# Storing tiles 0, 1 and 2 of a whitening kernel in two parts each

## The chip, the cores and the metric

The kernel runs on one core of a Trainium2 chip. The metric is the device time of one execution in microseconds, as the median of several runs. Times inside the kernel are counted from the start of the profiled span.

## What is computed

The input `x` is 32 pictures of 256 channels of 56 x 56 pixels, float32 (102.8 MB). The channels fall into 16 groups of 16. Each group is whitened with the inverse Cholesky factor of its covariance over all pictures, and then a gate per picture and channel is added:

```
xn   = x - mean over pictures and pixels
T    = xn as (16 groups, 16 channels, all samples)
cov  = (1 - 0.001) * T T' / N + 0.001 * I        # per group, 16 x 16
y    = inverse(cholesky(cov)) T                  # per group
g    = relu6(bn(w_fuse relu6(w_guide mean_pixels(y))))
out  = y + g[picture, channel]
```

The statistics need the whole of `x`, so `x` is read twice: once for the covariances, and once more to be whitened, except for 32 channels that stay on chip from the first reading.

## The kernel before

**Statistics.** Until about 270 us the kernel streams `x` through on-chip chunks, splits every value into two fp16 parts (ACT and DVE) and accumulates the covariances on PE. The last 32 channels stay in `chunks`. From about 272 to 285 us, DVE factors the 16 matrices and PE builds the weights. Meanwhile SP has already loaded tiles 0 to 7 for the second pass, as far as their buffer came free.

**Second pass.** The other 224 channels of 32 pictures make 56 tiles of 128 partitions x 3136 float32 (12,544 bytes a row, 1.606 MB a tile). Tile n lives in buffer n % 8 (`TS = 8`) and is worked in place. PE multiplies it in 7 pieces of 448 columns (`PIECES`, `PW`; line 839) into four PSUM banks in turn (`TB = 4`). Counted over all tiles, the even pieces are taken back into the tile with the bias added by ACT (line 468) and the odd ones by DVE (line 738). So ACT has four pieces of tile 0 (0, 2, 4 and 6) and three of tile 1 (8, 10 and 12), and so on in turn.

**Stores and loads.** ACT issues the store of a tile on its own DMA queue when both engines have taken all pieces (`store_tile`, line 475). The landing of the store counts `tile_stored` of the buffer up by 16. SP waits for that count (`stored(n)`, line 318) and issues the load of tile n + 8 into the same buffer (`load_tile`, line 368, from the loop at line 375). SP's queue is in order, so load 9 stands behind load 8. The 16 DMA engines serve the queues of SP and ACT together; in the page, q1 is SP's queue and q10 is ACT's.

**The kept channels.** From tile 4 on, PE also turns and whitens one "quad" of pixels of the 32 kept channels after each tile (lines 901 and 914), which ACT copies (line 484) and DVE takes (line 745). When the last quad is taken, SP issues the eight stores of the kept channels (line 382), behind all loads. The order on each engine is that of the code.

Of the kernel before, what the change touches and what calls it, by code (L numbers as in the profile page):

```python
# [32 lines left out]
def whiten_and_gate(nc, x, w_guide, w_fuse, bn_gamma, bn_beta, bn_mean, bn_var, out):  # L33
    B, C, H, W_ = x.shape
    HW = H * W_
# [31 lines left out]
    TS = 8  # L67
    PIECES = 7
    PW = HW // PIECES
    TB = 4  # L70
    QUAD0 = 4
    WARM = 58
    PX = 8
# [5 lines left out]
    assert HALVES == 2 and JB % 4 == 0 and T % TS == 0 and PAIR * Q == P and TYPES * PAIR == REST  # L79
    assert XS * CH * J == TS * HW and JB * P == TS * HW and PX * GS == P and QUADS * 2 == PS and QUAD0 + QUADS < T  # L80

    x_pix = x.rearrange("b c h w -> b c (h w)")
    out_pix = out.rearrange("b c h w -> b c (h w)")
# [3 lines left out]
    def kind_of(n):  # L87

        return 0 if n < TA else 1 + (n - TA) % TYPES

    def channels_of(dram, n):

        if n < TA:
            return dram[n, 0:P, :]
        t, u = (n - TA) % TYPES, (n - TA) // TYPES
        return dram[u * Q:(u + 1) * Q, P + t * PAIR:P + (t + 1) * PAIR, :].rearrange("b c f -> c b f")

    with ExitStack() as ctx:
# [3 lines left out]
        def sem(name):  # L102
            return ctx.enter_context(nc.semaphore(name))
# [13 lines left out]
        tile_at = tiles[:, :].rearrange("p (s f) -> p s f", s=TS)  # L117
# [156 lines left out]
        act_taken = sem("act_taken")  # L274
        dve_taken = sem("dve_taken")
        tile_stored = [sem(f"tile_stored{s}") for s in range(TS)]
# [29 lines left out]
        def even_pieces(n):  # L306

            return (n * PIECES + 1) // 2

        def odd_pieces(n):  # L310

            return n * PIECES // 2
# [4 lines left out]

        def stored(n):

            return 16 * (n // TS + 1)  # L320

        def tile_bias(n):

            if n < TA:
                return bias[:, 0, n:n + 1]
            return mixed_bias[:, (n - TA) % TYPES, (n - TA) // TYPES:(n - TA) // TYPES + 1]
# [8 lines left out]
        def _(sp):  # L335
# [39 lines left out]
            for n in range(T - TS):  # L375
                sp.wait_ge(tile_stored[n % TS], stored(n))
                load_tile(n + TS)
# [6 lines left out]
            for n in range(T - TS, T):  # L384
                sp.wait_ge(tile_stored[n % TS], stored(n))
# [14 lines left out]
        def _(act):  # L400
# [57 lines left out]
            act.wait_ge(pivots_ready, 1)  # L458
            nc.scalar.activation(root, pivots, ACT.Sqrt).then_inc(root_ready, 1)

            def take_tile(n):
                if n == TA:
                    act.wait_ge(mixed_ready, 1)
                for k in range(PIECES):
                    piece = n * PIECES + k
                    if piece % 2 == 0:
                        act.wait_ge(piece_ready, piece + 1)
                        nc.scalar.activation(tile_at[:, n % TS, k * PW:(k + 1) * PW], ps[:, piece % TB, 0:PW],  # L468
                                             ACT.Identity, bias=tile_bias(n)).then_inc(act_taken, 1)

            def store_tile(n):

                act.wait_ge(act_taken, even_pieces(n + 1))
                act.wait_ge(dve_taken, odd_pieces(n + 1))
                act.dma_start(channels_of(out_pix, n), tile_at[:, n % TS, :]).then_inc(tile_stored[n % TS], 16)

            def copy_quad(j):

                act.wait_ge(quad_turned, j + 1)
                if j == 0:  # L480
                    act.wait_ge(mixed_ready, 1)
                if j >= 2:
                    act.wait_ge(quad_whitened, j - 1)
                nc.scalar.activation(turned[j % 2].rearrange("p n m -> p (n m)"), ps[:, TURN[j % 2], :],  # L484
                                     ACT.Copy).then_inc(quad_copied, 1)

            act.wait_ge(bias_ready, 1)
            for n in range(T):
                take_tile(n)
                if QUAD0 <= n < QUAD0 + QUADS:  # L490
                    copy_quad(n - QUAD0)
                store_tile(n)

        @block.vector
        def _(dve):
# [223 lines left out]
            def take_kept_bias():  # L719

                dve.wait_ge(bias_turned, 1)
                step(nc.vector.tensor_copy(kept_bias[:, :, :].rearrange("p h c -> p (h c)"), at_kept_bias),
                     nc.vector.tensor_tensor(paired.rearrange("p (n q) -> p n q", q=Q),
                                             at_mixed_bias.rearrange("p (n q) -> p n q", q=Q),
                                             same_lane[:, :].unsqueeze(1).to_broadcast([P, TYPES * B // Q, Q]),
                                             ALU.mult))
                dve.sem_inc(kept_bias_ready, 1)
                step(nc.vector.tensor_reduce(mixed_bias.rearrange("p t u -> p (t u)"),
                                             paired.rearrange("p (n q) -> p n q", q=Q), AX.X, ALU.add))
                dve.sem_inc(mixed_ready, 1)  # L730

            def take_tile(n):

                for k in range(PIECES):
                    piece = n * PIECES + k
                    if piece % 2 == 1:
                        dve.wait_ge(piece_ready, piece + 1)
                        nc.vector.tensor_scalar(tile_at[:, n % TS, k * PW:(k + 1) * PW], ps[:, piece % TB, 0:PW],  # L738
                                                tile_bias(n), None, ALU.add).then_inc(dve_taken, 1)

            def take_quad(j):

                dve.wait_ge(quad_whitened, j + 1)
                for g in range(HALVES):
                    nc.vector.tensor_tensor(  # L745
                        kept_spots[:, g, :, j * 2:(j + 1) * 2].rearrange("p (c w) n -> p c w n", w=PX),
                        ps[:, WHITE[j % 2], g * 2 * P:(g + 1) * 2 * P].rearrange("p (n c w) -> p c w n", n=2, w=PX),
                        kept_bias[:, g, :].unsqueeze(2).unsqueeze(3).to_broadcast([P, GS, PX, 2]),
                        ALU.add).then_inc(quad_taken, 1)

            for n in range(T):
# [3 lines left out]
                if n == 3:  # L755
                    take_kept_bias()
                if QUAD0 < n <= QUAD0 + QUADS:
                    take_quad(n - QUAD0 - 1)

        @block.tensor  # L760
        def _(pe):
# [69 lines left out]
            def whiten_pieces(n, k0, k1):  # L831
                for k in range(k0, k1):
                    piece = n * PIECES + k

                    if piece >= TB and piece % 2 == 0:
                        pe.wait_ge(act_taken, piece // 2 + 1 - TB // 2)
                    elif piece >= TB:
                        pe.wait_ge(dve_taken, piece // 2 + 1 - TB // 2)
                    nc.tensor.matmul(ps[:, piece % TB, 0:PW], tile_weights[kind_of(n)],  # L839
# [44 lines left out]
            def spread_kept_bias():  # L884

                pe.wait_ge(bias_rows_ready, 2)
                nc.tensor.matmul(at_kept_bias, bias_rows.rearrange("p b q -> p (b q)"),
                                 ident[:, P - HALVES * GS:P], start=True, stop=True)
                for t in range(TYPES):
                    last = nc.tensor.matmul(at_mixed_bias[:, t * B:(t + 1) * B],  # L890
                                            pick_mixed[:, t * PAIR:(t + 1) * PAIR, :].rearrange("p c q -> p (c q)"),
                                            bias[:, 1, :], start=True, stop=True)
                last.then_inc(bias_turned, 1)

            def turn_quad(j):

                if j >= 2:
                    pe.wait_ge(quad_copied, j - 1)
                for g in range(HALVES):
                    for n in range(2):  # L900
                        last = nc.tensor.transpose(ps[:, TURN[j % 2], (g * 2 + n) * P:(g * 2 + n + 1) * P],  # L901
                                                   kept_spots[:, g, :, j * 2 + n], ident[:, :])
                last.then_inc(quad_turned, 1)
# [15 lines left out]
            for n in range(T):  # L919
# [4 lines left out]
                if n == 3:  # L924
                    spread_kept_bias()
                if QUAD0 <= n < QUAD0 + QUADS:
                    turn_quad(n - QUAD0)
# [25 lines left out]
```

## Time and profile before

| what | value |
|---|---|
| median of 3 runs | 727.68 us (727.22 to 728.96) |
| the profiled execution | 727.93 us |
| its span | 726.1 us |
| PE busy | 581.2 us, 80% |
| DVE busy | 423.0 us, 58% |
| ACT busy | 384.4 us, 53% |
| DMA | 296.00 MB, mean 408 GB/s over the span |
| one tile store, from issue to landing | 33.0 us median, 56 stores |
| one tile load, from issue to landing | 13.0 us median, 56 loads |

The 1.8 us between span and execution lie outside what the profile shows. "DMA share" is the mean busy share of the 16 DMA engines in a stretch. A packet counts in the slice in which it starts, with its whole duration, so a share can pass 1, most of all where packets wait. GB/s counts the bytes of the packets that start in the stretch. In the rows of a timeline, ACTq and SPq are the queues on which ACT and SP issue transfers. The number there is how long the issuing instruction took, not the transfer.

### The profile page before, as it was taken

The page shows a single profiled execution, that of the slowest core. Times are in us where ns is not written, and L with a number is a line of the kernel's source. Part 1 is how long each engine was busy: PE and PEld are TensorE (multiplying, and loading weights), DVE is VectorE, ACT ScalarE, POOL GpSimd, SP SyncE. Part 2 cuts the span into 40 slices and gives each one's busy share as a digit, 9 for nine tenths or more (in the row PEclk, how much of TensorE's full clock was granted, in tenths as well). Part 3 has the DMA queues.
Part 4 walks back from the last instruction along what each step waited for, and adds up shares of the span by engine and source line. Part 5 has one row for each costly group of instructions (what it writes and reads, how often), then busy time and mean ns, then how long its engine had stood idle before and what let it go on. Part 6 is the DMA issues. An engine that isn't in the chain of part 4 may idle for free.

```text
span 726.1 us, 12382 instructions
## 1 busy us (share of the span) xinstructions
PE 581.2 (80%) x4721; PEld 425.6 (59%) x4721; DVE 423.0 (58%) x506; ACT 384.4 (53%) x852; POOL 0.7 (0%) x6
## 2 busy tenths in 40 slices
PE   0487687878677989999999999999899999898200
PEld 0477677878677988556566656665555555554000
DVE  5888989999889986544444444444434444343100
ACT  5888888889889960444444444443333333332100
POOL 0000000000000000000000000000000000000000
PEclk9999999999999999999999999999999999999755
DMA  8999999999999999699999999999999999999997
GB/s 333 410 407 408 410 409 410 409 410 410 410 410 390 373 405 382 228 420 429 429 429 428 430 428 430 429 427 430 429 431 427 429 429 431 429 430 426 431 406 286
DMA packets 63758, 296.00 MB, mean 408 GB/s; under 512 B 6312, under 2 KB 16624, under 8 KB 49392
## 3 DMA queue, kind: packets, MB, share of 16 engines
q1 hardware_dynamic: 55296, 205.54, 70.4%
q10 hardware_dynamic: 8432, 90.05, 29.2%
q8 instruction: 19, 0.31, 0.2%
q14 instruction: 11, 0.09, 0.0%
HBM read 192.81 MB, written 102.76 MB: 407 GB/s over the span
## 4 chain that ended last, share of the span: by engine, by line
PE 35%; DMA 27%; SPq 23%; issue 3%; DVE 2%; ACT 2%; ACTq 0%; DVEq 0%
PE ps L839 26%; SPq L339 19%; DMA out_dram<-tiles 17%; DMA tiles<-in_x_dram 5%; DMA chunks<-in_x_dram 5%; SPq L363 4%; PE ps L914 3%; PE ps L901 2%; PE ps L829 2%; PE ps L777 2%; DVE tiles L563 1%; ACT tiles L434 1%; ACT tiles L419 1%; ACT tiles L439 0%; DVE tiles L572 0%
## 5 line engine op out<-in xcount | busy, mean ns | idle before, releaser
L777 PE MATMUL ps<-tiles 128*128 128x128 f16 x3136 | 191.3, 227 | 66.0 <-DVE tiles L563 64.6
L777 PEld LDWEIGHTS ps<-tiles 128*128 128x128 f16 x3136 | 188.7, 102 | 69.3 <-issue 68.3
L563 DVE TENSOR_TENSOR tiles<-chunks,tiles 128x3136 f16<-128x3136 f32 x56 | 191.7, 3423 | 21.1 <-ACT tiles L419 20.9
L419 ACT ACTIVATE tiles<-chunks 128x784 f16<-128x784 f32 x224 | 189.1, 846 | 25.7 <-DMA chunks<-in_x_dram 19.2
L839 PE MATMUL ps<-tiles,weights 128*128 128x448 f32 x448 | 174.1, 540 | 0.0
L839 PE MATMUL ps<-tiles,small 128*128 128x448 f32 x336 | 132.6, 546 | 17.5 <-DMA tiles<-in_x_dram 17.5
L468 ACT ACTIVATE tiles<-ps,bias 128x448 f32<-128x448 f32 x112 | 70.9, 634 | 118.5 <-PE ps L839 110.8
L839 PEld LDWEIGHTS ps<-tiles,weights 128*128 128x128 f32 x448 | 82.7, 190 | 71.5 <-issue 70.8
L738 DVE TENSOR_SCALAR tiles<-ps,bias 128x448 f32<-128x448 f32 x112 | 76.6, 684 | 78.5 <-PE ps L839 78.5
L468 ACT ACTIVATE tiles<-ps,small 128x448 f32<-128x448 f32 x84 | 53.3, 634 | 109.1 <-PE ps L839 109.1
L839 PEld LDWEIGHTS ps<-tiles,small 128*128 128x128 f32 x336 | 61.9, 190 | 76.0 <-issue 53.5
L738 DVE TENSOR_SCALAR tiles<-ps,small 128x448 f32<-128x448 f32 x84 | 57.5, 684 | 82.6 <-PE ps L839 82.6
L745 DVE TENSOR_TENSOR chunks<-ps,kept_bias 128x256 f32<-128x256 f32 x98 | 37.1, 420 | 50.5 <-PE ps L914 50.5
L914 PE MATMUL ps<-spread_pixels,small 128*128 128x128 f32 x392 | 51.8, 275 | 0.0
L914 PEld LDWEIGHTS ps<-spread_pixels,small 128*128 128x128 f32 x392 | 48.2, 193 | 0.4 <-issue 0.4
L419 ACT ACTIVATION_READ_ACCUMULATOR tiles<-chunks x224 | 41.8, 187 | 0.0
L901 PEld LDWEIGHTS ps<-ident,chunks 128*128 128x128 f32 x196 | 30.7, 200 | 18.0 <-issue 18.0
L484 ACT ACTIVATE small<-ps 128x512 f32<-128x512 f32 x49 | 29.1, 593 | 13.9 <-PE ps L901 13.9
L434 ACT ACTIVATE tiles<-chunks 128x392 f16<-128x392 f32 (+1 forms) x64 | 30.8, 483 | 1.9 <-DMA chunks<-in_x_dram 1.9
L572 DVE TENSOR_TENSOR tiles<-chunks,tiles 128x1568 f16<-128x1568 f32 (+2 forms) x20 | 28.8, 1463 | 3.5 <-ACT tiles L434 3.5
L901 PE MATMUL ps<-ident,chunks 128*128 128x128 f32 x196 | 30.7, 279 | 0.0
L829 PE MATMUL ps<-ident 128*128 128x128 f32 x120 | 13.9, 277 | 0.0
(114 smaller groups left out, 88.9 us busy)
## 6 DMA issues: line engine op xcount, KB each, us to landing
chunks<-in_x_dram SPq DMA_DIRECT2D x248, 392.0 KB, 11.8
tiles<-in_x_dram SPq DMA_DIRECT2D x56, 1568.0 KB, 13.0
out_dram<-tiles ACTq DMA_DIRECT2D x56, 1568.0 KB, 33.0
out_dram<-chunks SPq DMA_DIRECT2D x8, 1568.0 KB, 26.4
chunks<-in_x_dram SPq DMA_DIRECT2D x4, 464.0 KB, 9.3
chunks<-in_x_dram SPq DMA_DIRECT2D x4, 320.0 KB, 6.5
small<-in_L_conv_w_guide_dram ACTq DMA_DIRECT2D x1, 64.0 KB
small<-in_L_conv_w_fuse_dram ACTq DMA_DIRECT2D x1, 64.0 KB
```

Of the source, the lines that this page charges most:

```text
L339: sp.dma_start(chunk_at[q:P:Q, slot, u * LO_C:(u + 1) * LO_C], x_quarter[q][:, bass.ds(first_channel + u * LO_C, LO_C), :]).then_inc(x_lan ...
L419: nc.scalar.activation(hi[s][:, c], chunk_kw[:, slot, c % CH], ACT.Identity, accum_out=sums[:, bass.ds(i * (2 * GS) + (s * GS + c), 1)]).t ...
L434: nc.scalar.activation(hi[g][:, c, k0:k1], kept_kw[:, g, c, k0:k1], ACT.Identity, accum_out=accumulated(g, e)[:, c:c + 1]).then_inc(hi_rea ...
L468: nc.scalar.activation(tile_at[:, n % TS, k * PW:(k + 1) * PW], ps[:, piece % TB, 0:PW], ACT.Identity, bias=tile_bias(n)).then_inc(act_tak ...
L484: nc.scalar.activation(turned[j % 2].rearrange("p n m -> p (n m)"), ps[:, TURN[j % 2], :], ACT.Copy).then_inc(quad_copied, 1)
L563: nc.vector.tensor_tensor(lo[s][:, c:c + LO_C], chunk_kw[:, slot, u * LO_C:(u + 1) * LO_C], hi[s][:, c:c + LO_C], ALU.subtract).then_inc(l ...
L738: nc.vector.tensor_scalar(tile_at[:, n % TS, k * PW:(k + 1) * PW], ps[:, piece % TB, 0:PW], tile_bias(n), None, ALU.add).then_inc(dve_take ...
L745: nc.vector.tensor_tensor(kept_spots[:, g, :, j * 2:(j + 1) * 2].rearrange("p (c w) n -> p c w n", w=PX), ps[:, WHITE[j % 2], g * 2 * P:(g ...
L777: last = nc.tensor.matmul(cov[s], parts[:, s, k, :], parts[:, s, k, :], start=(k == 0), stop=(k == JB - 1))
L839: nc.tensor.matmul(ps[:, piece % TB, 0:PW], tile_weights[kind_of(n)], tile_at[:, n % TS, k * PW:(k + 1) * PW], start=True, stop=True).then ...
L901: last = nc.tensor.transpose(ps[:, TURN[j % 2], (g * 2 + n) * P:(g * 2 + n + 1) * P], kept_spots[:, g, :, j * 2 + n], ident[:, :])
L914: last = nc.tensor.matmul(ps[:, WHITE[j % 2], (g * 2 + n) * P:(g * 2 + n + 1) * P], turned[j % 2][:, g * 2 + n, :], spread_pixels[:, g, :] ...
```

## The change

Tiles 0, 1 and 2 (`HALVED = 3`) are stored in two parts, both from ACT's queue. The left part is pieces 0 to 3 (`CUT = 4`): 1792 columns, 7,168 bytes a row, 0.918 MB. `store_left` issues it inside `take_tile`, after ACT's piece with k = 2 or 3, and waits until DVE too has taken its pieces up to k = 3. The right part is pieces 4 to 6: 1344 columns, 5,376 bytes a row, 0.688 MB. It is issued by `store_tile`, where the whole tile was issued before. Each part counts `tile_stored` of its buffer up by 16, so `stored(n)` for buffers 0, 1 and 2 is 16 higher, and the load into such a buffer waits for both parts. Tiles 3 to 55 are stored whole as before.

```diff
+    HALVED = 3
+    CUT = 4
...
         def stored(n):
 
-            return 16 * (n // TS + 1)
+            return 16 * (n // TS + 1 + (1 if n % TS < HALVED else 0))
...
+            def store_left(n):
+                act.wait_ge(act_taken, (n * PIECES + CUT + 1) // 2)
+                act.wait_ge(dve_taken, (n * PIECES + CUT) // 2)
+                act.dma_start(channels_of(out_pix[:, :, 0:CUT * PW], n),
+                              tile_at[:, n % TS, 0:CUT * PW]).then_inc(tile_stored[n % TS], 16)
+
             def take_tile(n):
...
+                        if n < HALVED and CUT - 2 <= k < CUT:
+                            store_left(n)
...
-                act.dma_start(channels_of(out_pix, n), tile_at[:, n % TS, :]).then_inc(tile_stored[n % TS], 16)
+                f = CUT * PW if n < HALVED else 0
+                act.dma_start(channels_of(out_pix[:, :, f:HW], n), tile_at[:, n % TS, f:HW]
+                              ).then_inc(tile_stored[n % TS], 16)
```

On ACT, tiles 0 to 3 stand like this before (L468 takes a piece, L475 issues a store):

```order
L468 ACTIVATE tiles<-ps,bias 128x448 [waits piece_ready,bias_ready]
L468 ACTIVATE tiles<-ps,bias 128x448 [waits piece_ready] x3
L475 DMA out_dram<-tiles 128x3136 [waits dve_taken,act_taken]
L468 ACTIVATE tiles<-ps,bias 128x448 [waits piece_ready] x3
L475 DMA out_dram<-tiles 128x3136 [waits dve_taken,act_taken]
L468 ACTIVATE tiles<-ps,bias 128x448 [waits piece_ready] x4
L475 DMA out_dram<-tiles 128x3136 [waits dve_taken,act_taken]
```

And now (L476 takes a piece, L466 issues a left part, L486 a right part or, from tile 3 on, a whole tile):

```order
L476 ACTIVATE tiles<-ps,bias 128x448 [waits piece_ready,bias_ready]
L476 ACTIVATE tiles<-ps,bias 128x448 [waits piece_ready]
L466 DMA out_dram<-tiles 128x1792 [waits dve_taken,act_taken]
L476 ACTIVATE tiles<-ps,bias 128x448 [waits piece_ready] x2
L486 DMA out_dram<-tiles 128x1344 [waits dve_taken,act_taken]
L476 ACTIVATE tiles<-ps,bias 128x448 [waits piece_ready] x2
L466 DMA out_dram<-tiles 128x1792 [waits dve_taken,act_taken]
L476 ACTIVATE tiles<-ps,bias 128x448 [waits piece_ready]
L486 DMA out_dram<-tiles 128x1344 [waits dve_taken,act_taken]
L476 ACTIVATE tiles<-ps,bias 128x448 [waits piece_ready] x2
L466 DMA out_dram<-tiles 128x1792 [waits dve_taken,act_taken]
L476 ACTIVATE tiles<-ps,bias 128x448 [waits piece_ready] x2
```

A left part now stands after ACT's second piece of each of the three tiles, with the rest of ACT's pieces behind it; the right part stands where the whole store stood.

## Rows read from the trace of the kernel before

**Rows 1.** The page's part 2: the span in 40 equal slices.
```profile
DMA  8999999999999999699999999999999999999997
GB/s 333 410 407 408 410 409 410 409 410 410 410 410 390 373 405 382 228 420 429 429 429 428 430 428 430 429 427 430 429 431 427 429 429 431 429 430 426 431 406 286
```

**Rows 2.** Windows, by stage: stretch, length, five engines' busy time, PEclk, DMA share, GB/s.
```profile
272.00:285.00 13.00, 13.00 (x118) 12.97 (x117) 11.40 (x51) 1.17 (x8) 0.00 (x0) 1.00 1.01 424
...
290.00:295.00 5.00, 5.00 (x17) 2.73 (x17) 2.50 (x5) 2.39 (x4) 0.00 (x0) 1.00 0.00 0
...
320.00:360.00 40.00, 40.00 (x158) 24.33 (x157) 19.17 (x34) 16.58 (x27) 0.00 (x0) 1.00 1.01 428
...
400.00:500.00 100.00, 100.00 (x393) 60.66 (x393) 47.57 (x83) 41.81 (x68) 0.00 (x0) 1.00 1.01 429
...
600.00:680.00 80.00, 67.23 (x245) 38.79 (x243) 31.43 (x54) 26.66 (x44) 0.00 (x0) 1.00 1.01 429
```

**Rows 3.** The chain that ended last, its final third: start, us, what.
```profile
495.73 40.69 DMA out_dram<-tiles
536.43 12.31 DMA tiles<-in_x_dram
```

**Rows 4.** Windows of one microsecond, from the first store on; columns as in rows 2.
```profile
295.00:296.00 1.00, 1.00 (x4) 0.53 (x3) 0.68 (x1) 0.13 (x2) 0.00 (x0) 1.00 0.21 88
...
299.00:300.00 1.00, 1.00 (x4) 0.54 (x3) 0.33 (x1) 0.55 (x1) 0.00 (x0) 1.00 0.48 201
300.00:301.00 1.00, 1.00 (x5) 0.44 (x4) 0.35 (x1) 0.14 (x1) 0.00 (x0) 1.00 0.00 0
301.00:302.00 1.00, 1.00 (x4) 0.54 (x3) 0.68 (x1) 0.57 (x2) 0.00 (x0) 1.00 1.21 151
302.00:303.00 1.00, 1.00 (x4) 0.53 (x3) 0.33 (x1) 0.56 (x1) 0.00 (x0) 1.00 0.59 151
303.00:304.00 1.00, 1.00 (x5) 0.44 (x4) 0.35 (x1) 0.58 (x1) 0.00 (x0) 1.00 0.92 351
...
314.00:315.00 1.00, 1.00 (x4) 0.46 (x3) 0.18 (x2) 0.63 (x1) 0.00 (x0) 1.00 0.97 326
315.00:316.00 1.00, 1.00 (x4) 0.57 (x3) 0.53 (x1) 0.41 (x1) 0.00 (x0) 1.00 1.09 389
316.00:317.00 1.00, 1.00 (x4) 0.49 (x3) 0.65 (x1) 0.23 (x1) 0.00 (x0) 1.00 0.88 364
```

**Rows 5.** Timeline of ACT: start, us, what it does, idle time before and its releaser.
```profile
292.90 0.64 ACT L468 ACTIVATE tiles<-ps,bias 128x448 f32<-128x448 f32 x1 [0.78 <-PE ps L839]
...
295.07 0.39 ACTq L475 DMA_DIRECT2D out_dram<-tiles  x1
...
297.41 0.63 ACT L468 ACTIVATE tiles<-ps,bias 128x448 f32<-128x448 f32 x1 [0.87 <-PE ps L839]
...
300.44 0.37 ACTq L475 DMA_DIRECT2D out_dram<-tiles  x1
...
311.71 0.34 ACTq L475 DMA_DIRECT2D out_dram<-tiles  x1
```

**Rows 6.** Timeline of DVE: its pieces 3, 13 and 17.
```profile
292.15 0.68 DVE L738 TENSOR_SCALAR tiles<-ps,bias 128x448 f32<-128x448 f32 x1 [0.50 <-PE ps L839]
...
299.67 0.69 DVE L738 TENSOR_SCALAR tiles<-ps,bias 128x448 f32<-128x448 f32 x1 [0.82 <-PE ps L839]
...
302.67 0.68 DVE L738 TENSOR_SCALAR tiles<-ps,bias 128x448 f32<-128x448 f32 x1 [0.82 <-PE ps L839]
```

**Rows 7.** Timeline, SP's queue: the issues of loads 8 and 9.
```profile
300.26 0.33 SPq L368 DMA_DIRECT2D tiles<-in_x_dram  x1
...
311.06 0.33 SPq L368 DMA_DIRECT2D tiles<-in_x_dram  x1
```

**Rows 8.** Windows of one microsecond near the end, when only stores are left; columns as in rows 2.
```profile
716.00:717.00 1.00, 0.00 (x0) 0.00 (x0) 0.00 (x0) 0.00 (x0) 0.00 (x0) 0.50 1.04 405
723.00:724.00 1.00, 0.00 (x0) 0.00 (x0) 0.00 (x0) 0.00 (x0) 0.00 (x0) 0.50 0.06 25
```

## The prediction

> **What bounds the kernel now.** I read the slices first. In the DMA row, nearly every slice holds an 8 or a 9, and there is one visible dent, in slice 17, where the rate falls to 228 GB/s [rows 1]. The stages say what lies around it. From 320 us on the DMA share is 1.01 in each stage, at 428 or 429 GB/s, and it does not matter that PE is busy all the time until 500 us and only 67.23 of 80 us after 600 [rows 2]. So in the second pass the DMA engines are the limit, and PE only uses up a lead of eight loaded tiles. The end of the chain agrees: a store of 40.69 us, most of it time in the queue, then the load that waits for that store [rows 3]. When a resource works without a pause up to the end, its end is its work plus the time it stood idle before. Hence I looked for idle time of the DMA engines, and there is one place. Between 290 and 295 us the share is 0.00 [rows 2], since tiles 0 to 7 are loaded and nothing can be stored yet. The first store moves 88 KB before 296, so it began to flow at about 295.8 [rows 4]; it was issued at 295.07 [rows 5], that is 0.73 us earlier. A second hole follows. Tile 0 has flowed out a little before 300, load 8 is issued at 300.26 [rows 7], nothing moves from 300 to 301, and the load then starts slowly, with 151, 151 and 351 KB in three microseconds [rows 4]. After that the engines are full.
>
> **The change, part by part.**
>
> *First store.* Store 0 waited for piece 6. The left part waits for pieces 0 to 3. ACT has taken 0 and 2 by then; DVE takes piece 3 from 292.15 to 292.83 [rows 6]. From the end of a DVE piece to the issue that waits for it there are 0.08 us: piece 13 ends at 299.67 + 0.69 = 300.36, and store 1 goes at 300.44 [rows 5, 6]. So the left part is issued at 292.91, and 295.07 - 292.91 = **2.16 us** of idle time go. It flows from 293.64 for 0.918 MB / 0.429 = 2.14 us, to 295.78. The right part is issued at 295.07 as the whole was, and would flow from 295.80, so it joins on with no gap. All of tile 0 is then out 2.14 us earlier.
>
> *Load 8 and the second hole.* Load 8 waits for both parts and moves with them: 300.26 - 2.14 = 298.12. What comes from ACT at that moment is no longer store 1 at 300.44 but its left part, after ACT's piece 10, which ends at 297.41 + 0.63 = 298.04 [rows 5]; issued at 298.07, say. The silent part of the hole therefore stays as long as it was, because both transfers still need their 0.7 us or more from issue to flow. The slow start of the load need not stay. From 301 to 304 it left 3 x 429 - (151 + 151 + 351) = 634 KB unmoved, 1.48 us at 429 GB/s [rows 2, 4]. Now 0.918 MB of store lie beside it. Store 1 was issued as close behind load 8 as 0.18 us, and did not help, as the 151s show; I take that to be because the load was ahead of it. The nearest row for a load that starts with stores queued from the first moment is load 9, issued at 311.06 [rows 7] behind store 2: it shows 326, 389 and 364 KB, which is 208 KB or 0.48 us unmoved [rows 4]. So the slow start gives back between 0 and 1.48 us, and I take 1.48 - 0.48 = **1.00 us**, by load 9.
>
> *Shorter rows.* A tile's rows go out as 7,168 and 5,376 bytes in place of 12,544. No row of the trace has these sizes. The nearest are the stores of the kept channels, with 3,136 bytes (784 values), at 405 GB/s [rows 8] against 429. For 1.606 MB that is 3.97 in place of 3.74 us, 0.22 us for three more packets a row, so 0.07 for one more, and about **0.2 us** for three tiles. Bounds: 0, and 3 x 0.22 = 0.7 us if the parts ran at the kept stores' rate. A gain is excluded here, since each row needs one more packet.
>
> *ACT's queue.* Three more issues of 0.34 to 0.39 us [rows 5], and a wait for DVE. Behind left part 0 stand ACT's pieces 4 and 6. Piece 4 started at 292.90 [rows 5]; now the issue runs from 292.91 to 293.30, so it starts 0.4 us late and ends at 293.9. PE wants its bank for piece 8, four pieces of 0.75 us after piece 4 (ACT's pieces are 1.5 us apart), at about 295.1. That leaves 1.2 us. For left part 1 nothing is late: DVE's piece 9 came before ACT's piece 10, and the issue fits into the 0.87 us for which ACT waits [rows 5]. Left part 2 waits for DVE's piece 17, to 302.67 + 0.68 = 303.35 [rows 6], and delays the next piece by some 0.3 us, with the same slack. Cost: nothing, covered by ACT's idle time. If the cover were gone, 0.4 us would be added to a store's issue. SP keeps its order and gets no instruction more; POOL and PE are untouched.
>
> *Does the gain reach the end?* It would be lost if the DMA engines ran out of work later on, because PE does not make its tiles sooner. The tight place is store 3, still issued at 311.71 [rows 5], so flowing from 312.4. Before that, three stores and loads 8 and 9 can flow: 5 x 3.74 = 18.7 us of work from 293.64, plus a hole of about 1.5, plus 0.5 and 0.2, end at 314.5. Load 9 waits for store 1, which is out by about 307, so it is there in time. That leaves 2 us of cover. Later PE's tiles come faster than the 7.5 us that a store and a load take together, so the cover grows. At the end the last engine alone still works at 723 us, share 0.06 or one of sixteen [rows 8]. It had the same holes, and moves with the rest.
>
> *Sum.* 2.16 + 1.00 - 0.2 = 2.96, say 2.9 us. Against the profiled execution: 727.93 - 2.9 = 725.0. That execution lies 0.25 us above the median of 727.68, so I predict **724.8 us**. With the bounds, the gain is 2.16 + 1.48 = 3.6 at best (724.1) and 2.16 - 0.7 = 1.5 at worst (726.2). A measurement can tell about 0.3% from no change, here 2.2 us, so the line for faster is 725.5.
>
> **The rivals.**
>
> *The slow start stays.* If load 8 gets ahead of left part 1, even by little, the engines wait for its first reads as they do now. For it: the two issues are only 0.05 us apart, and store 1 was of no use at 0.18 us behind. Against it: a left part in front flows at full rate at once, as store 0 did. Gain 2.16 - 0.2 = 1.96, so 725.7: just inside no change.
>
> *The supply gives out.* If load 9 is late, store 3 at 311.71 is too late as well, and the engines stand idle between. Each microsecond there is lost in full; at 1.5 us the gain is 1.4 and the time 726.3. Against it are the 2 us of cover above. If all the gain were lost in this way or another, the time would be 727.7.
>
> *Each part pays its own start.* This one ends slower. The trace shows what a start costs when nothing flows beside it: from load 8's issue to the flow some 0.75 us, and before that the landing of store 0, in all about 1.5 us without data between 299 and 301 [rows 4]. If each of the three added transfers stopped the engines for such a time, 4.5 us would be added, and with 0.2 for the rows 727.68 + 4.7 - 2.16 = 730.2. It decides from about 0.7 us a part, where the gain is gone, and gives slower by 0.3% from 1.4. Against it: while loads queue behind one another, from 272 to 285 us, the share is 1.01 at 424 GB/s [rows 2], and successive transfers show no hole; and here each right part is issued while its left part, or a load, still flows.
>
> The Trainium skill ("DMA: Bandwidth & Descriptors", Rules for kernel authors) speaks for this rival: for the most bandwidth it asks for 1 MiB or more in a transfer. Both parts (0.88 and 0.66 MiB) are under that, the whole was over it. Its fitted fixed cost is about 2 us a transfer (Anatomy of one DMA, measured for the path through GpSimd); an estimate by that is 3 x 2.0 = 6 us, if all of it were exposed, and 731.7 us. The 1.01 from 272 to 285 us [rows 2] speaks for the fixed part being hidden in a full queue, but no row here has transfers of this size.
>
> *The change does not do what it says.* If load 8 were issued at 300.26 as now, only the first hole would be filled, and the time saved there would be idle again before load 8. It waits for both parts, but the right one is short, so I give this little; 727.7.
>
> **How the numbers follow.** Forecast, 724.8 (own range 724.1 to 726.2): 0.55. Slow start stays, 725.7: 0.17. Supply gives out or the gain is lost, 726.3 to 727.7: 0.18. Each part pays, 730.2: 0.10. Faster by over 0.3% holds most of the forecast and a little of the second case: 0.58. Within 0.3%: 0.32. Slower: 0.10. The range leaves out the slower case and little else: 723.8 to 727.7.
>
> **What would show it.** Right: an issue of ACT's queue at about 292.9, bytes from 293.6 on, load 8 issued at about 298.1, more than the 151 KB in each of the first microseconds of that load, a DMA share near 1 from there to the end, and the same pieces at the same times on PE. Wrong: a microsecond with a low share between 304 and 320 (supply), a hole after each part (starts), a rate under 428 GB/s from 320 on, or a last engine that lags by more than it does now.

## The result, and the profile after

| | before | changed |
|---|---|---|
| first series, medians of 22 runs each | 728.11 us | 727.00 us (725.89 to 728.79) |
| ratio, 95% interval | | 0.9984 (0.9976 to 0.9992) |
| second series, 35 and 11 runs | 728.35 us | 727.29 us, ratio 0.9977 (0.9965 to 0.9989) |
| third series, 21 and 11 runs | 728.42 us | 726.84 us, ratio 0.9986 (0.9976 to 0.9995) |
| profiled execution, and its span | 727.93 us, 726.1 us | 726.91 us, 724.8 us |

The ratios are taken over all executions and not from the two medians, so they differ a little from these. The change is worth 0.16% in the first series, about 1.1 us: real, but within the 0.3% that the forecast called no change. 2.9 us had been forecast. The forecast of 724.8 us started from a median of 727.68; the kernel before measured 728.11 here, so 0.4 of the 2.2 us between 724.8 and 727.00 is the starting point, and 1.8 is the gain.

The slices after, against [rows 1]:

```profile
DMA  9999999999999999699999999999999999999997
GB/s 337 410 407 408 410 410 410 410 410 409 410 410 390 373 405 390 235 419 428 429 429 430 430 428 428 429 428 431 429 430 426 430 429 430 429 430 427 427 408 297
```

The dent in slice 17 is still there: 235 where 228 stood. The stages, against [rows 2] (stretch, length, busy time of five engines, PEclk, DMA share, GB/s):

```profile
272.00:285.00 13.00, 13.00 (x104) 13.00 (x104) 11.21 (x50) 0.98 (x5) 0.00 (x0) 0.87 1.01 423
290.00:295.00 5.00, 5.00 (x19) 2.77 (x20) 2.00 (x5) 1.40 (x3) 0.00 (x0) 1.00 0.00 0
320.00:360.00 40.00, 40.00 (x158) 24.23 (x157) 19.17 (x34) 16.58 (x27) 0.00 (x0) 1.00 1.01 429
400.00:500.00 100.00, 100.00 (x393) 60.72 (x392) 47.58 (x83) 41.76 (x69) 0.00 (x0) 1.00 1.01 429
600.00:680.00 80.00, 69.16 (x246) 39.45 (x244) 31.42 (x54) 26.89 (x44) 0.00 (x0) 0.98 1.01 429
```

From 320 us on nothing has changed: share 1.01, 429 GB/s. But PE's granted clock from 272 to 285 us is 0.87 where it was 1.00, and no byte moves before 295 us although the first part of a store now goes earlier. The reason stands in the rows of DVE after (start, us, what it does, idle before and releaser):

```profile
284.26 0.41 DVE L688 TENSOR_TENSOR small<-small 16x256 f32<-16x256 f32 x1
...
287.10 0.41 DVE L691 COPY small<-ps 16x256 f32<-16x256 f32 x1 [2.42 <-PE ps L857]
...
292.12 0.22 DVE L709 TENSOR_TENSOR bias<-small 128x64 f32<-128x64 f32 x1
```

The factor was ready at 284.67, but PE was still busy with the matmuls that keep its clock up (`WARM`, line 829 before), since it ran them partly at half clock, and DVE waited 2.42 us. The same rows before show a wait of 0.79:

```profile
285.69 0.41 DVE L679 COPY small<-ps 16x256 f32<-16x256 f32 x1 [0.79 <-PE ps L845]
...
290.71 0.23 DVE L697 TENSOR_TENSOR bias<-small 128x64 f32<-128x64 f32 x1
```

The bias, with which the second pass begins, was ready at 292.34, 1.4 us later than the 290.94 of the kernel before. The change touches nothing ahead of that point. So everything below is counted from the bias.

ACT's queue after, against [rows 5]:

```profile
292.37 1.16 ACT L476 ACTIVATE tiles<-ps,bias 128x448 f32<-128x448 f32 x2 [9.30 <-DVE bias L709]
294.33 0.38 ACTq L466 DMA_DIRECT2D out_dram<-tiles  x1
294.76 0.64 ACT L476 ACTIVATE tiles<-ps,bias 128x448 f32<-128x448 f32 x1 [1.23 <-PE ps L851]
...
296.48 0.37 ACTq L486 DMA_DIRECT2D out_dram<-tiles  x1
...
299.48 0.37 ACTq L466 DMA_DIRECT2D out_dram<-tiles  x1
...
313.12 0.34 ACTq L486 DMA_DIRECT2D out_dram<-tiles  x1
```

And SP's issues of loads 8 and 9, against [rows 7]:

```profile
299.60 0.33 SPq L370 DMA_DIRECT2D tiles<-in_x_dram  x1
...
309.97 0.33 SPq L370 DMA_DIRECT2D tiles<-in_x_dram  x1
```

The first store is issued 1.99 us after the bias, where it was 4.13: 2.14 us earlier. Load 8 follows at 7.26 in place of 9.32. The store of tile 3 stands at 20.78, as before. The microseconds in which load 8 starts, against [rows 4]:

```profile
298.00:299.00 1.00, 1.00 (x5) 0.44 (x4) 0.68 (x1) 0.18 (x1) 0.00 (x0) 1.00 1.04 425
299.00:300.00 1.00, 1.00 (x4) 0.56 (x3) 0.43 (x1) 0.45 (x1) 0.00 (x0) 1.00 0.04 11
300.00:301.00 1.00, 1.00 (x4) 0.51 (x3) 0.26 (x1) 0.63 (x1) 0.00 (x0) 1.00 0.79 229
301.00:302.00 1.00, 1.00 (x4) 0.44 (x3) 0.68 (x1) 0.00 (x0) 0.00 (x0) 1.00 0.96 222
302.00:303.00 1.00, 1.00 (x4) 0.57 (x3) 0.42 (x1) 0.64 (x1) 0.00 (x0) 1.00 0.99 400
303.00:304.00 1.00, 1.00 (x4) 0.50 (x3) 0.26 (x1) 0.63 (x1) 0.00 (x0) 1.00 1.27 461
304.00:305.00 1.00, 1.00 (x4) 0.45 (x3) 0.68 (x1) 0.00 (x0) 0.00 (x0) 1.00 0.87 342
305.00:306.00 1.00, 1.00 (x4) 0.38 (x2) 0.41 (x1) 0.63 (x1) 0.00 (x0) 1.00 0.94 353
306.00:307.00 1.00, 1.00 (x6) 0.73 (x6) 0.78 (x4) 0.63 (x1) 0.00 (x0) 1.00 0.97 315
307.00:308.00 1.00, 1.00 (x3) 0.46 (x3) 0.96 (x3) 0.00 (x0) 0.00 (x0) 1.00 0.94 330
```

This is the surprise. The left part of tile 1 does lie beside the load now (the 229 KB at 300 are its bytes), and the engines are counted as occupied, share 0.96 at 301. Yet they move 222 KB. In the eight microseconds from 300 on, 2,652 of 8 x 429 = 3,432 KB flow; 780 KB or 1.82 us are missing. Before, the eight microseconds from 301 on had these in sum:

```profile
301.00:309.00 8.00, 8.00 (x25) 4.15 (x24) 4.97 (x10) 3.35 (x6) 0.00 (x0) 1.00 0.95 339
```

There 8 x (429 - 339) = 720 KB were missing, 1.68 us. The two queues apart show what held the engines (q1 has the loads, q10 the stores: packets, MB, share of the 16 engines' time). First the eight microseconds before, then the eight after:

```profile
q1 hardware_dynamic: 136, 1.61, 62.9%
q10 hardware_dynamic: 88, 1.10, 32.2%
...
q1 hardware_dynamic: 137, 1.61, 62.4%
q10 hardware_dynamic: 168, 1.05, 34.2%
```

Load 8, 1.61 MB, takes 5.0 us of the engines' time in either kernel (62.9% and 62.4% of 8 us). At the rate of the loads from 320 to 360 us after (7.89 MB in 46.3% of 40 us) it would take 3.8. The stores get what is left, 1.10 MB before and 1.05 after. So slow reads hold the engines, and stores queued beside them do not flow in their place. The stores are not quite at full rate either: at 300, where no byte of the load moves yet, 229 KB of them take a share of 0.79, where 429 GB/s would ask for 0.53. The microsecond from 314 to 315 before, the first of the three that stand for load 9's start [rows 4], looks like this by queue:

```profile
q1 hardware_dynamic: 26, 0.33, 96.7%
q10 hardware_dynamic: 8, 0.00, 0.5%
```

All of its bytes are the load's; stores brought none.

### The profile page after: what moved, and what is told of

It reads as the page before. It is cut to its first block, busy times and chain, and to the rows that moved or that the text cites. A ratio compares the mean times of both kernels' runs of the same rounds, so it can differ in the third digit from the quotient of the medians.

```text
span 724.8 us, 12388 instructions
## 1 busy us (share of the span) xinstructions
PE 586.9 (81%) x4721; PEld 430.2 (59%) x4721; DVE 422.2 (58%) x506; ACT 382.8 (53%) x852; POOL 0.7 (0%) x6
## 4 chain that ended last, share of the span: by engine, by line
PE 39%; DMA 25%; SPq 16%; issue 4%; DVE 4%; ACT 4%; ACTq 0%; DVEq 0%
PE ps L851 26%; DMA out_dram<-tiles 15%; SPq L341 12%; DMA tiles<-in_x_dram 7%; PE ps L789 6%; SPq L365 4%; DVE tiles L575 3%; PE ps L926 3%; DMA chunks<-in_x_dram 3%; ACT tiles L421 3%; PE ps L841 2%; PE ps L913 2%; ACT tiles L436 1%; ACT tiles L441 0%; DVE tiles L584 0%
## 5 line engine op out<-in xcount | busy, mean ns | idle before, releaser
L789 PE MATMUL ps<-tiles 128*128 128x128 f16 x3136 | 193.7, 228 | 62.5 <-DVE tiles L575 59.8
L789 PEld LDWEIGHTS ps<-tiles 128*128 128x128 f16 x3136 | 191.0, 103 | 65.7 <-issue 64.8
L851 PE MATMUL ps<-tiles,small 128*128 128x448 f32 x336 | 134.3, 552 | 16.3 <-DMA tiles<-in_x_dram 16.3
L476 ACT ACTIVATE tiles<-ps,bias 128x448 f32<-128x448 f32 x112 | 70.9, 634 | 120.1 <-PE ps L851 110.8
L476 ACT ACTIVATE tiles<-ps,small 128x448 f32<-128x448 f32 x84 | 53.3, 634 | 109.6 <-PE ps L851 109.6
L851 PEld LDWEIGHTS ps<-tiles,small 128*128 128x128 f32 x336 | 62.4, 191 | 75.9 <-issue 54.6
L841 PE MATMUL ps<-ident 128*128 128x128 f32 x120 | 15.5, 296 | 0.0
```

The source lines that it names most:

```text
L789: last = nc.tensor.matmul(cov[s], parts[:, s, k, :], parts[:, s, k, :], start=(k == 0), stop=(k == JB - 1))
L841: nc.tensor.matmul(ps[:, SPARE, 0:P], ident[:, :], ident[:, :], start=True, stop=True)
```

## The experiments

All runs in one table. The bias is the end of DVE's row that writes it (line 697 before); "less bias" is the span less that moment; GB/s is the rate over the 29 us after it; a gain "by bytes" is what more was moved in these 29 us, divided by 429 GB/s. The last column is the profiled execution's time less its span.

| kernel | median us | before in the same series | span | bias | less bias | GB/s | outside |
|---|---|---|---|---|---|---|---|
| before (first profile) | 728.11 | | 726.1 | 290.94 | 435.2 | 305 | 1.83 |
| before_again | 729.59 | 728.13 | 728.8 | 293.81 | 435.0 | 306 | 1.82 |
| before_more | 728.49 | 728.42 | 727.7 | 292.79 | 434.9 | 306 | 1.77 |
| changed (first profile) | 727.00 | 728.11 | 724.8 | 292.34 | 432.5 | 337 | 2.11 |
| after_again | 727.29 | 728.35 | 725.1 | 291.80 | 433.3 | 334 | 2.12 |
| after_more | 726.84 | 728.42 | 724.7 | 291.29 | 433.4 | 338 | 2.14 |
| one | 726.74 | 728.50 | 724.3 | 290.86 | 433.4 | 328 | 1.76 |
| one_cut6 | 728.02 | 728.50 | 726.0 | 291.18 | 434.8 | 310 | 1.74 |
| read_again | 726.55 | 728.50 | 724.1 | 292.26 | 431.8 | 344 | 2.10 |
| trickle | 726.87 | 728.13 | 723.6 | 291.05 | 432.5 | 349 | 2.08 |
| hold | 727.65 | 728.13 | 725.3 | 291.04 | 434.3 | 325 | 2.10 |
| half_one | 726.19 | 728.13 | 725.9 | 292.90 | 433.0 | 341 | 1.83 |
| half_loads | 725.19 | 728.50 | 722.3 | 290.92 | 431.4 | 356 | 2.09 |
| half_loads_more | 724.55 | 728.42 | 722.5 | 291.46 | 431.0 | 361 | 2.06 |
| before_w48 | 728.64 | 728.35 | 726.0 | 291.29 | 434.7 | 306 | 1.77 |
| after_w48 | 728.30 | 728.35 | 725.7 | 292.05 | 433.7 | 332 | 2.10 |
| one_w48 | 731.43 | 728.35 | 732.2 | 294.55 | 437.7 | 270 | 1.83 |

**Fewer clock-keeping matmuls.** The first thought was to take the scatter of the start out of the comparison.

```diff
-    WARM = 58
+    WARM = 48
```

> The kernel before with WARM = 48 in place of 58: ten clock-keeping matmul pairs fewer ahead of the turning of the factor, so that even at half clock for 3.4 us they end before the factor is ready (about 282.9 us at full clock, 284.6 with one such stretch). Theory A (in some executions these matmuls run at half clock and hold up the second pass by up to 1.6 us; that is noise on the comparison and not the change): faster than the kernel before by 0.2 to 1.0 us in the median, with a smaller spread. Theory B (the start of the second pass does not decide): within 0.3 us of the kernel before.

> The changed kernel with WARM = 48. Theory A (reads of load 8 start as slowly as before, so the halves give about 2.1 us of earlier store and nothing more, and the clock-keeping matmuls hide some of it): 1.9 to 2.2 us under before_w48, with the first store 2.1 us earlier after the bias is ready. Theory B (half of the 2.1 us is lost again before the end, whatever the matmuls do): about 1.1 us under before_w48.

> HALVED = 1 with WARM = 48: only tile 0 in two parts, tiles 1 and 2 whole. Theory A (the left part of tile 1 does not fill load 8's slow start): the same as after_w48 within 0.4 us, perhaps 0.1 to 0.2 us faster for fewer short rows. The forecast's step (left part 1 beside load 8 gives 1.0 us): about 1.0 us slower than after_w48, and microseconds of 151 KB again after load 8 is issued.

It failed in an instructive way: nothing got faster (ratios to the kernel before 1.0014, 0.9995 to 1.0032; 1.0003, 0.9984 to 1.0022; 1.0028, 1.0010 to 1.0045), and the scatter grew, to 725.5 up to 731.6 us for after_w48. By its median, 0.3 us over the kernel before, before_w48 falls to theory B, but one of its executions took 734.10 us. In one_w48 (`HALVED = 1` as well) PE paused ahead of the factor and its clock then fell, just as the second pass began. PEclk is the last figure but two:

```profile
286.00:288.00 2.00, 1.19 (x21) 1.03 (x21) 1.10 (x4) 0.00 (x0) 0.00 (x0) 1.00 0.95 393
288.00:290.00 2.00, 1.84 (x11) 1.20 (x10) 0.74 (x3) 0.00 (x0) 0.00 (x0) 0.94 0.43 182
290.00:292.00 2.00, 2.00 (x6) 1.01 (x6) 0.18 (x1) 0.00 (x0) 0.00 (x0) 0.50 0.00 0
```

A granted clock of 0.50 is the lower of PE's two levels, 1.2 GHz. The pieces came out more slowly, the first store went 3.56 us after the bias in place of 1.99 (298.11 against 294.55), and the execution took 734.03 us. So the start of the second pass does decide, and these matmuls earn their time. The comparison of one_w48 with after_w48 says nothing on the halves, since one ran its first tiles at half clock. after_w48 is another miss of theory A: its first store goes 1.98 us after the bias, yet less the bias it is only 1.0 us under before_w48, the size of theory B. There load 8 went 9.20 us after the bias and not 7.26, because one DMA engine was still moving tile 0 from 299 to 300 us (share 0.06, one of sixteen). That this accounts for the whole difference is not shown.

**The kernels once more.** No edit.

> The changed kernel once more, for a second profile. Theory A: the same stretch from load 8's issue to 320 us, with slow first microseconds, and a second pass that begins when the clock-keeping matmuls end; if no half-clock stretch falls on them, the bias is ready near 291.0 us and the end some 1.4 us earlier than in the first profile. Theory B: the same start time of the second pass gives no earlier end.

> The kernel before once more, for a second profile: 8.8 to 8.9 MB at 29 us after the bias, while the bias itself is ready up to a microsecond earlier or later than 290.9 us. If the start of the second pass is steady without the change: 290.9 within 0.2 us.

The kernel before shows the same late start as the first profile after. In before_again the clock fell during the clock-keeping matmuls, and the bias came 2.9 us later than in its first profile, more than the microsecond expected:

```profile
274.00:276.00 2.00, 2.00 (x11) 2.00 (x11) 1.86 (x7) 0.25 (x2) 0.00 (x0) 0.50 1.03 439
```

Of the 2.9 us, this stretch is worth 1.6: DVE waited 2.43 us for PE in place of 0.79. The other 1.25 us were lost earlier, since ACT's root inside the factor (line 459) began at 284.33 and not at 283.08. So the start is scatter of either kernel, and less bias it is 435.2 and 435.0 us: the second pass itself is the same to 0.2 us. after_again has no half-clock stretch, but its root came late (283.95) and its bias at 291.80; its span is 0.3 us longer than the first profile's and not 1.4 shorter as expected, because less bias it is 0.8 longer. That spread lies in the last DMA engine: from the moment at which it alone still works (share 0.06) to the end of the span there are 3.0 us in the first profile after and 3.8 in after_again.

**Only tile 0 in two parts, and a later cut.**

```diff
-    HALVED = 3
+    HALVED = 1
```

and for one_cut6 also

```diff
-    CUT = 4
+    CUT = 6
```

> HALVED = 1: only tile 0 is stored in two parts. Theory A (all that counts is the 2.1 us by which tile 0 leaves earlier; load 8's slow reads hold the DMA engines whatever lies beside them): the same time as the changed kernel within 0.5 us, and the same bytes moved 29 us after the bias is ready (9.7 MB, against 8.9 MB before) within 0.1 MB. The forecast's step (left part 1 fills load 8's slow start, 1.0 us): 1.0 us slower than the changed kernel and 9.3 MB.

> HALVED = 1 and CUT = 6: tile 0 alone in two parts, the left one after piece 5, issued 0.65 us ahead of the right one in place of 2.15. Theory A (the gain is the time by which the first bytes leave earlier): 0.65 us of it, so 9.1 to 9.2 MB at 29 us after the bias, and 0.5 to 0.8 us under the kernel before. Rival (a split as such brings or costs something whatever its place): the same bytes and time as with HALVED = 1 and CUT = 4.

one_cut6 goes the way of theory A, but by less than half of it. It sends the first part 0.64 us earlier than the whole tile went and moves 310 in place of 305 or 306 GB/s, 9.0 MB, where 9.1 to 9.2 were expected. That is 0.3 us by bytes and 0.2 by the span less bias, out of 0.64. The median is 0.5 us below; its ratio of 0.9997 (0.9986 to 1.0008) cannot tell that from nothing. one keeps the whole lead of tile 0 (2.15 us between its two parts), of which 1.5 us arrive by bytes and 1.6 by the span less bias. Its median (726.74) equals that of the changed kernel: halving tiles 1 and 2 buys nothing that can be measured in time. In the 29 us the changed kernel moves some 9 GB/s more than one (6 to 10 in its three profiles), 0.26 MB or 0.6 us, and loses 0.3 us of it outside the span (last column). So neither expectation holds wholly: the two further halves bring 0.6 us in the span's beginning, not the 1.0 forecast and not nothing. By the span less bias it is 0 to 0.9 us, and one has a single profile.

**What makes load 8 slow?**

```diff
+            sp.wait_ge(tile_landed[TS - 1], 16)
+            sp.wait_ge(left_stored, 16)
+            sp.dma_start(tile_at[:, TS - 1, 0:PW], channels_of(x_pix[:, :, 0:PW], TS - 1)
+                         ).then_inc(again_landed, 16)
             for n in range(T - TS):
                 sp.wait_ge(tile_stored[n % TS], stored(n))
```

> The changed kernel with one redundant read: when the left part of store 0 has landed, 0.23 MB of tile 7 are read once more into the place where they lie already, so that reads are under way just before load 8. If slow reads are the price of the first reads after a pause: load 8's microseconds at 230 KB go to 400 or more, up to 1.0 us faster than the changed kernel less 0.5 us for the 0.23 MB. If they belong to load 8 or to that time in the kernel: still 200 to 350 KB in the microseconds after load 8's issue, and 0.3 to 0.6 us slower than the changed kernel.

In this run the left part of store 0 counts a semaphore of its own, and PE waits for the redundant read ahead of tile 7. For trickle, four reads of 128 columns stand there in a row, each waiting for the one before; for hold the loop waits, at n = 0, for `tile_stored[1]` too.

> The changed kernel with four small redundant reads (64 KB each, of tile 7 into the place where it lies), one after another from the landing of tile 7 on, so that reads never pause for more than some 2 us before load 8. If a pause of the reads is what makes load 8 slow: 400 GB/s or more from load 8's second microsecond on, and 0.8 to 1.2 us less than the changed kernel. If not: the same 220 to 350 KB in its microseconds and the same time as the changed kernel within 0.5 us.

> The changed kernel with load 8 held back until store 1 has landed too, some 4 us later. If the slow reads belong to the first load after the stores have begun: they come with load 8, 4 us later. If they belong to a time after the bias (8 to 15 us): load 8 flows at 400 GB/s or more from its second microsecond on. Either way idle time is added, 1 to 3 us, and the time grows by as much.

In read_again the small read moves until 300.2 and load 8's first packets start in 301, and that microsecond still moves 215 KB; 255 and 271 come at 305 and 306. In the eight microseconds from 300 on 0.70 MB are missing, where the changed kernel missed 0.78. Take the redundant 0.23 MB away and 9.75 MB are left after 29 us, as in the changed kernel. The time came out otherwise than expected: not 0.3 to 0.6 us slower, but at a ratio of 0.9969 (0.9959 to 0.9980) and 431.8 us less bias no slower than the changed kernel. Why is not known. With trickle, a small read flowed every 2 to 3 us, the last from 298.0 to 298.8, and load 8 was issued at 298.62:

```profile
299.00:300.00 1.00, 1.00 (x4) 0.44 (x4) 0.22 (x1) 0.63 (x1) 0.00 (x0) 1.00 1.09 452
300.00:301.00 1.00, 1.00 (x4) 0.53 (x3) 0.46 (x1) 0.07 (x1) 0.00 (x0) 1.00 1.06 301
301.00:302.00 1.00, 1.00 (x4) 0.55 (x3) 0.68 (x1) 0.57 (x1) 0.00 (x0) 1.00 1.12 253
302.00:303.00 1.00, 1.00 (x4) 0.44 (x4) 0.21 (x1) 0.63 (x1) 0.00 (x0) 1.00 0.80 314
```

The bytes at 299 and 300 are stores, which were issued before; load 8's first packets come after 301.6. At 300 the stores alone move only 301 KB at a share of 1.06, so the reads are not all that is slow there. From 300 on 784 KB are missing in eight microseconds, as in the changed kernel. A long pause of the reads is therefore not the cause, or not the whole of it. A pause of 1 to 1.5 us (read_again) or of 2.8 us (trickle) was left. In hold, load 8 goes 4 us later, at 303.66, and the slow microseconds come with it:

```profile
304.00:305.00 1.00, 1.00 (x4) 0.27 (x2) 0.72 (x2) 0.61 (x1) 0.00 (x0) 1.00 0.83 229
305.00:306.00 1.00, 1.00 (x6) 0.77 (x7) 0.78 (x4) 0.64 (x1) 0.00 (x0) 1.00 0.76 231
306.00:307.00 1.00, 1.00 (x4) 0.53 (x3) 0.93 (x4) 0.00 (x0) 0.00 (x0) 1.00 1.03 396
```

The 229 KB at 304 are again stores; load 8's packets begin at 305. So the slow microseconds belong to the first tile load that follows stores, not to a moment of the kernel. Why they are slow stays open. Holding the load back costs 1 to 2 us less bias, as expected.

**Loads in two parts as well.**

```diff
-                sp.wait_ge(tile_stored[n % TS], stored(n))
-                load_tile(n + TS)
+                if n < HALVED:
+                    sp.wait_ge(left_stored[n], 16)
+                    load_part(n + TS, 0, CUT * PW)
+                sp.wait_ge(tile_stored[n % TS], stored(n))
+                if n < HALVED:
+                    load_part(n + TS, CUT * PW, HW)
+                else:
+                    load_tile(n + TS)
```

`store_left` counts its own semaphore, and `landed(n)` waits for both parts.

> The changed kernel, and loads 8, 9 and 10 in two parts as well: the left part of load 8 is issued when the left part of store 0 has landed, and so on. Theory A: the microsecond without data after tile 0 has left is filled by reads that are issued 2 us earlier; another 0.8 to 1.4 us on top of the changed kernel, 10.1 to 10.3 MB at 29 us after the bias. Rival (the slow reads only begin earlier and take the stores' place, or short reads are slower still): no gain over the changed kernel, 9.7 MB.

> Store 0 and load 8 alone in two parts (HALVED = 1 with the half loads). Theory A (the gain over the changed kernel is the microsecond without data after tile 0 has left, which only load 8's left part fills): within 0.4 us of the kernel with three halved stores and loads, about 3 us under the kernel before, and 10.0 to 10.3 MB at 29 us after the bias. Rival (each of the three halved loads brings a third of it): 1.0 us slower than with three.

> Stores 0 to 2 and loads 8 to 10 in two parts, once more: span less bias 431.2 to 431.7 us, and a median 2.5 to 3.7 us under the kernel before, 1.0 to 1.9 under the changed kernel. If the first series was lucky in its start: less than 1.0 us under the changed kernel.

This version beats both kernels: 725.19 us against 728.50 in one series (ratio 0.9959, 0.9946 to 0.9971) and 724.55 against 728.42 in another (0.9950, 0.9937 to 0.9964). The left part of load 8 is issued at 296.55, while the right part of store 0 still flows, and the microsecond without data is gone; only the slow reads remain:

```profile
297.00:298.00 1.00, 1.00 (x4) 0.44 (x4) 0.33 (x1) 0.61 (x1) 0.00 (x0) 1.00 1.21 344
298.00:299.00 1.00, 1.00 (x4) 0.52 (x3) 0.68 (x1) 0.13 (x2) 0.00 (x0) 1.00 0.79 237
299.00:300.00 1.00, 1.00 (x4) 0.56 (x3) 0.35 (x1) 0.53 (x1) 0.00 (x0) 1.00 0.95 323
```

The second series did better than expected: 3.9 us under the kernel before and 2.3 under the changed one, with 431.0 us less bias. With `HALVED = 1` (half_one) it is 726.19 us (0.9972, 0.9956 to 0.9989), 1.9 us under the kernel before in its own series where the three halves are 3.3 and 3.9 under theirs, and 341 against 356 to 361 GB/s. Less bias it is 433.0, only 0.4 under one, which has no halved load. So the theory that load 8's left part alone brings the gain was wrong; the halves of stores 1 and 2 and of loads 9 and 10 count too, and no run parts these.

**A further pair.**

> The changed kernel a third time, beside the kernel before on the same chip. Theory A (counted from the bias the change brings 2.0 to 2.3 us, and the start of the second pass moves by up to 3 us between executions of either kernel): span less bias 432.4 to 433.4 us, whatever the bias does, and a median 1.0 to 2.3 us under the kernel before. Theory B (part of the gain is lost after the bias): span less bias above 434 us.

> The kernel before a third time. Theory A: span less bias 434.9 to 435.3 us, with the bias anywhere from 290.8 to 294. Theory B: nothing that differs from theory A here; it shows by how much two series of the same kernel differ in their medians.

Less bias, the three profiles of the kernel before give 435.2, 435.0 and 434.9, those of the changed kernel 432.5, 433.3 and 433.4: a gain of 2.0 us in the mean, and no loss after the bias. Only one DMA engine is left 431.3 to 431.5 us after the bias in all three of the kernel before and 429.3 to 429.5 in all three of the changed kernel, about 2.0 us earlier. From there to the end of the span it is 3.4 to 3.7 us before and 3.0, 3.8 and 4.0 after, which makes the spread of the changed kernel. The bias of one and the same kernel moves between 290.9 and 293.8.

## Why the prediction was wrong, point by point

- **The bound: right.** The DMA engines limit the second pass, and what is saved at its start reaches the end. By bytes, 337 - 305 = 32 GB/s over 29 us are 0.93 MB or 2.2 us (2.0 in after_again), and the span less the bias shrinks by 2.0.
- **First store, 2.16 us: right.** 2.14 measured, as the time by which the store goes earlier. The right part joined on with no hole, share 1.04 and 425 GB/s in its last full microsecond. Load 8 came 2.06 us earlier, forecast 2.14. What this lead alone is worth at the end is less: 1.5 to 1.6 us in one.
- **The slow start of load 8, 1.00 us: this step failed.** I took the nearest row, load 9's start, to show that stores beside a load fill its slow microseconds. They do not: 1.82 us are missing in eight where 1.68 were, so this term measured -0.14 us. The row did not show it either: no bytes of stores lay beside load 9 in its microsecond from 314 on, so it started less slowly than load 8 for a reason that no run here shows. The silent time before load 8, which I had left as it was, shrank: 228 + 429 = 657 KB missing from 299 to 301 before, 418 KB from 299 to 300 now, 0.56 us less. Together the second hole gave 0.4 us and not 1.0. The rival "the slow start stays" names the right mechanism, and its gain of 1.96 us is the 2.0 less bias, but with the wrong reason: the load was not ahead of the left part, which was issued 0.12 us before it and whose bytes moved first.
- **Shorter rows, 0.2 us:** not measured by itself. For tile 0, load 8 lost 0.08 us of the store's lead (2.14 to 2.06), near the 0.07 forecast for a tile. The sum fits: 2.14 + 0.4 - 0.2 = 2.3, where the bytes say 2.0 to 2.2.
- **ACT's queue, nothing: right.** ACT's piece 4 came 0.5 us late (294.76 against 292.90 and 1.4 for the later start); the right part still went 4.14 us after the bias, where the whole had gone.
- **Supply: right.** After load 8 no microsecond up to 320 has a share under 0.91; the lowest rate, 326 GB/s at 315 where load 9 starts, stood at 314 before. Store 3 is no limit.
- **A start for each part: refuted at the DMA engines.** The Trainium skill ("DMA: Bandwidth & Descriptors", Rules for kernel authors) asks for 1 MiB or more in a transfer for the most bandwidth; the prediction's estimate by the fixed cost in the same page (Anatomy of one DMA) was 6 us for three more. The trace does not bear it out here: parts of 0.88 and 0.66 MiB ran at 400 to 444 GB/s, 425 in the mean, from 308 to 313 in a full queue. Three halved tiles do cost something, but elsewhere, in the next point.
- **Not foreseen: time outside the span.** The profiled executions lie 1.74 to 1.83 us above their span with no tile or one in two parts, and 2.06 to 2.14 us with three: 0.3 us of the gain. In the other executions it is 1.73 to 1.91 and 2.05 to 2.23, so the two groups never meet. Why is not shown. 2.0 - 0.3 leaves 1.7 us; the three series measured 1.1, 1.1 and 1.6 in their medians, and all three intervals take 1.7 in. What is left between them was not told apart from the scatter of the start.

In sum, the forecast gain of 2.9 us stands against 1.7 by the profiles and 1.1 in the first series, whose interval of 0.6 to 1.7 just takes the 1.7 in. Of the 1.2 us from 2.9 to 1.7, the second hole makes 0.6 (the slow reads alone 1.1, of which the shorter silence gave 0.56 back), and 0.3 lies outside the span; the other 0.3 was not told apart. My chance of 0.58 for faster rested on the term of the slow reads: without its 1.00 us the forecast was 1.96, under the 2.2 that were called faster.

## What to carry to other kernels

Where a stage is bound by transfers, look for the idle time at its start, and count only the bytes that leave earlier; what lay queued beside a slow read was no filler here. A store that is cut so that its first part leaves earlier was worth at most the lead of the very first part (1.6 of 2.15 us in one, 0.2 of 0.64 in one_cut6); a further gain of 1.7 to 2.0 us less bias came from cutting the loads that wait for the stores as well, so that the refill starts while the rest still leaves. When a gain of a few microseconds is tested, count from an event behind the last thing that scatters, here the bias, before reading the medians.

## What was not expected of the hardware

- While the first load after stores ran, the DMA engines moved 222 to 461 KB a microsecond for some 7 us and were counted as occupied (changed kernel). It was so too with small reads shortly before the load (read_again, trickle), and 4 us later when the load was held back (hold). The load's 1.61 MB took 5.0 us of the engines' time; from 320 us on loads and stores together ran at 429 GB/s.
- The clock-keeping matmuls can themselves meet a stretch at a granted clock of 0.50, in either kernel, and hold up what follows by 1.6 us (DVE waited 2.43 in place of 0.79). With a factor that itself came up to 1.25 us later, the bias moved between 290.9 and 293.8 us. Ten fewer of them let PE pause, and its clock fell to 0.50 at the first pieces instead.
- With three halved tiles the execution was 0.3 us longer outside the profiled span, in every execution; with one halved tile it was not.
